# The second pass of an eight-layer hybrid block, rearranged into one long loop of mixing steps

### What does this kernel compute?

```python
def second_pass(x, w_qkv, w_o, log_p, log_a, w1, b1, w2, b2, W, b_lin):   # x: 512 x 128, for each sequence
    h = layer_norm(x)
    q, k, v = rope(h @ w_q), rope(h @ w_k), h @ w_v            # 16 heads of 64
    scores = einsum('bhid,bhjd->bhij', q, k) / 8
    kerple = -softplus(log_p) * log1p(softplus(log_a) * |i - j|)
    combined = concat([scores, kerple], heads)                  # 32 channels for each pair (i, j)
    refined = gelu(combined @ w1 + b1) @ w2 + b2                # 16 heads back
    p = softmax(where(j <= i, scores + kerple + refined, -inf)) # over j
    x = x + (p @ v) @ w_o
    return x + layer_norm(x) @ W + b_lin
```

### What does the change do?

The work of all stages is put into one list of 64 mixing steps per sequence, and each engine's program runs through that list. In the steps of block `ib` go: the exponentials four steps behind the Gelu, the divisions, the transposes of the first half of this block and of the second half of the block before, the value products and the output product of the block before (steps 5 and 7), the scores of the next block (from step 0, 3 or 4 on), and in blocks 2 and 3 the layer norm and the projections of the next sequence. Behind step 63 of a sequence stand the first block's scores of the next sequence, the rest of the last block's transposes, its value products, the next sequence's V, and the closing layer norm and linear map. All of this added work uses two PSUM banks in turn (`use`); the other six stay with the mixing steps. A start section ahead of the loop does the projections, V and first scores of sequence 0; the last pass through the loop does them once more for a sequence that isn't used (a copy of sequence 0's input). The projection's weights come in 10 pieces through a ring of 4. The first pass computes the same as before. The core of the diff:

```diff
+        class BankUses:
+            def __init__(self):
+                self.uses, self.count, self.table = [], dict(act=0, dve=0), {}
+            def add(self, key, emptied_by):
+                self.count[emptied_by] += 1
+                self.table[key] = (len(self.uses) % 2, emptied_by, self.count[emptied_by])
+                self.uses.append(key)
+            def bank(self, key):
+                return PS[:, self.table[key][0], :]
+            def emptied(self, key):
+                return self.table[key][2]
+        start_uses, body_uses = BankUses(), BankUses()
+        def emptied_by(ib, q, jb):
+            return "dve" if ib < 2 or (ib == 2 and jb == 0) else "act"
+        def tp_count(ib, q):
+            return 4 * sum(range(1, ib + 1)) + (q + 1) * (ib + 1)
+        def raw_block(a):
+            return (a + 1) % TT
+        SCORES_FROM = (0, 3, 4)
...
+            def use(uses, key, by):
+                uses.add(key, by)
+                if len(uses.uses) > 2:
+                    _, earlier_by, n = uses.table[uses.uses[-3]]
+                    pe.wait_ge(e_taken_act if earlier_by == "act" else e_taken_dve, n)
+                return uses.bank(key)
+            def features(uses, key, k):
+                for half in range(2):
+                    to = use(uses, (key, half), "act")
+                    for tt in range(2 * half, 2 * half + 2):
+                        pe.wait_ge(tr_in, TT * k + tt + 1)
+                        ins = nc.tensor.transpose(to[:, P * (tt % 2):P * (tt % 2 + 1)], XN[:, tt, :], ident)
+                    ins.then_inc(tr_psum, 1)
+            def piece_ready(m):
+                pe.wait_ge(e_w[m % 4], 16 * (m // 4 + 1))
...
+            def project(uses, n):
+                m = n // 2
+                if n == 0:
+                    pe.wait_ge(e_taken_act, uses.emptied(("x", 1)))
+                if n % 2 == 0:
+                    piece_ready(m)
+                for i in range(2):
+                    to = use(uses, ("qk", n, i), "dve")
+                    ins = mm(to, ring[:, m % 4, 256 * (n % 2) + P * i:256 * (n % 2) + P * (i + 1)], XT, start=True, stop=True)
+                ins.then_inc(e_qk, 1)
+            def values(uses, r):
+                if r < 2:
+                    piece_ready(8 + r)
+                to = use(uses, ("v", r), "act")
+                mm(to, tok(XT, r // 2), ring[:, r % 2, :], start=True, stop=True).then_inc(e_vp, 1)
+            def score(uses, a, h):
+                ib = raw_block(a)
+                if a == 3 and h == 0:
+                    pe.wait_ge(e_add, 16)
+                to = use(uses, ("score", a, h), "act")
+                rows_ = slice(64 * (h % 2), 64 * (h % 2) + 64)
+                mm(to[:, 0:P * (ib + 1)], QT[rows_, h // 2, P * ib:P * (ib + 1)], KT[rows_, h // 2, 0:P * (ib + 1)],
+                   start=True, stop=True).then_inc(e_sc, 1)
...
+            def transposed(ib, q, jbs):
+                for jb in jbs:
+                    if jb <= ib:
+                        to = use(body_uses, ("T", ib, q, jb), emptied_by(ib, q, jb))
+                        if jb == 0:
+                            pe.wait_ge(e_div, GROUPS * ib + 4 * q + 4)
+                            if q < 3:
+                                pe.wait_ge(e_zero, 3 * ib + q + 1)
+                        for g4 in range(4):
+                            ins = nc.tensor.transpose(to[:, P * g4:P * (g4 + 1)], mixed(ib, 4 * q + g4, P * jb, P * (jb + 1)), ident)
+                        ins.then_inc(e_tp, 1)
+            def attended(ib):
+                for by, sem_ in (("act", e_taken_act), ("dve", e_taken_dve)):
+                    emptied = [body_uses.emptied(("T", ib, 3, jb)) for jb in range(ib + 1) if emptied_by(ib, 3, jb) == by]
+                    if emptied:
+                        pe.wait_ge(sem_, max(emptied))
+                for j in range(2):
+                    to = use(body_uses, ("pv", ib, j), "act")
+                    for c in range(4 * j, 4 * j + 4):
+                        for a in range(2):
+                            o = to[64 * a:64 * a + E_HD, P * (c % 4):P * (c % 4 + 1)]
+                            for jb in range(ib + 1):
+                                ins = mm(o, V[:, jb, 2 * c + a, :], probs_T[:, jb, :, 2 * c + a], start=jb == 0, stop=jb == ib)
+                    ins.then_inc(e_pv, 1)
+            def output(ib):
+                to = use(body_uses, ("y", ib), "dve")
+                for c in range(8):
+                    if c % 4 == 0:
+                        pe.wait_ge(e_taken_act, body_uses.emptied(("pv", ib, c // 4)))
+                    ins = mm(to[:, 0:D], e_oT[:, P * c:P * (c + 1)], W["e_out"][:, D * c:D * (c + 1)], start=c == 0, stop=c == 7)
+                ins.then_inc(e_y, 1)
...
+            features(start_uses, "x", 0)
+            for n in range(16):
+                project(start_uses, n)
+            for r in range(8):
+                values(start_uses, r)
+            for h in range(E_HEADS):
+                score(start_uses, 3, h)
+            pe.drain().then_inc(sequence_ended, 1)
+            pe.wait_ge(sequence_go, PAIRS + 1)
+            with pe.Fori(0, B) as b:
+                mix(0)
+                mix(1)
+                for ib in range(TT):
+                    for g in range(GROUPS):
+                        n = GROUPS * ib + g
+                        if n + 2 < TT * GROUPS:
+                            mix(n + 2)
+                        mix_back(n)
+                        if ib and g in (1, 2):
+                            transposed(ib - 1, 2, range(2 * g - 2, 2 * g))
+                        if ib == 2 and g == 2:
+                            features(body_uses, "x", 0)
+                        if ib and g in (3, 4):
+                            transposed(ib - 1, 3, range(2 * g - 6, 2 * g - 4))
+                        if ib and g == 5:
+                            attended(ib - 1)
+                        if ib and g == 7:
+                            output(ib - 1)
+                        if ib < 3 and 0 <= g - SCORES_FROM[ib] < 8:
+                            score(body_uses, ib, 2 * (g - SCORES_FROM[ib]))
+                            score(body_uses, ib, 2 * (g - SCORES_FROM[ib]) + 1)
+                        if g in (9, 10):
+                            transposed(ib, 0, range(2 * g - 18, 2 * g - 16))
+                        if ib == 2 and g >= 12:
+                            project(body_uses, g - 12)
+                        if ib == 3 and g < 12:
+                            project(body_uses, 4 + g)
+                        if g in (13, 14):
+                            transposed(ib, 1, range(2 * g - 26, 2 * g - 24))
+                for h in range(8):
+                    score(body_uses, 3, h)
+                transposed(3, 2, range(4))
+                for h in range(8, 16):
+                    score(body_uses, 3, h)
+                transposed(3, 3, range(4))
+                attended(3)
+                for r in range(4):
+                    values(body_uses, r)
+                output(3)
+                for r in range(4, 8):
+                    values(body_uses, r)
+                features(body_uses, "out_x", 1)
...
+            def into_mixing_layout(a, ib, q):
+                for g in range(4 * q, 4 * q + 4):
+                    n = width(ib, g)
+                    sp.dma_start(mixed(ib, g, 0, n), raw[QROWS * g:QROWS * (g + 1), :, 0:n]).then_inc(e_dma[q], 16)
...
+            def sequence(b):
+                sp.wait_ge(e_copied, 1)
+                sp.dma_start(x_in, tokens(after_front[bass.ds(b + 1, 1)])).then_inc(x_loaded, 16)
+                for m in range(4):
+                    load_piece(m)
+                sp.wait_ge(e_taken_act, body_uses.emptied(("score", 0, 15)))
+                for q in range(4):
+                    into_mixing_layout(0, 1, q)
+                sp.wait_ge(e_taken_act, body_uses.emptied(("score", 1, 15)))
+                sp.wait_ge(e_pv, 2)
+                for q in range(4):
+                    into_mixing_layout(1, 2, q)
+                sp.wait_ge(e_taken_act, body_uses.emptied(("score", 2, 15)))
+                sp.wait_ge(e_pv, 4)
+                for q in range(2):
+                    into_mixing_layout(2, 3, q)
+                sp.wait_ge(e_tp, tp_count(2, 1))
+                into_mixing_layout(2, 3, 2)
+                load_later_piece(4)
+                sp.wait_ge(e_tp, tp_count(2, 2))
+                into_mixing_layout(2, 3, 3)
+                for m in range(5, 10):
+                    load_later_piece(m)
+                sp.wait_ge(e_taken_act, body_uses.emptied(("score", 3, 15)))
+                sp.wait_ge(e_pv, 6)
+                for q in range(4):
+                    into_mixing_layout(3, 0, q)
+                sp.wait_ge(x_done, 1)
+                sp.dma_start(tokens(out[bass.ds(b, 1)]), X).then_inc(out_stored, 16)
+                end_of(4)
...
+            def exponential(ib, g):
```

(135 more changed lines are left out.)

1600 lines of the change are left out of this document (781 added, 819 removed).

### What does the profiler show before the change?

One profiled execution on the slowest core, in us unless ns is written; L12 is line 12 of the kernel. 1 busy time (PEld: TensorE's weight loads), 2 busy tenths in 40 slices (PEclk: granted clock), 3 DMA queues, 4 the chain that ended last, 5 costly groups with the idle time before them and its releaser, 6 DMA issues.

```text
span 4587.9 us, 55676 instructions
## 1 busy us (share of the span) xinstructions
PE 3488.8 (76%) x19898; PEld 1810.3 (39%) x19898; DVE 2241.7 (49%) x6019; ACT 1674.8 (37%) x3845; POOL 1019.7 (22%) x1432
## 2 busy tenths in 40 slices
PE   5787677876787678778778778777688787787777
PEld 3444353434343344334243343334343342443433
DVE  4535745385617652673434534344443434345343
ACT  1243322342154224325424524335344254245243
POOL 0111411151024211252222122121121212221221
PEclk9797878887888779787987978978878878878788
DMA  2000000000000000001212111111212112021111
GB/s 79 5 1 1 5 5 1 1 0 10 1 1 0 6 0 1 0 30 29 51 33 42 34 34 40 36 47 34 53 22 50 37 31 49 32 42 34 34 40 36
DMA packets 88867, 113.25 MB, mean 25 GB/s; under 512 B 17121, under 2 KB 82657, under 8 KB 87138
## 3 DMA queue, kind: packets, MB, share of 16 engines
q1 hardware_dynamic: 88546, 109.18, 10.2%
HBM read 33.66 MB, written 4.19 MB: 8 GB/s over the span
## 4 chain that ended last, share of the span: by engine, by line
PE 44%; DVE 19%; SPq 11%; ACT 8%; issue 8%; DMA 5%; POOL 5%; DVEq 0%; POOLq 0%
SPq L381 11%; PE banks L1593 6%; DMA work<-work 4%; DVE work L982 4%; PE banks L1528 4%; PE banks L1366 4%; PE banks L1549 3%; ACT work L724 3%; PE banks L1507 3%; PE banks L1565 3%; PE banks L1508 3%; PE banks L1308 2%; DVE work L1155 2%; DVE work L1147 2%; PE banks L1379 2%
## 5 line engine op out<-in xcount | busy, mean ns | idle before, releaser
L509 POOL TENSOR_TENSOR work<-work,weights_e 128x224 f32<-128x224 f32 (+15 forms) x512 | 339.4, 665 | 1419.6 <-PE banks L1549 1419.5
L1549 PE MATMUL banks<-work,weights_e 32*64 32x32 f32 (+15 forms) x4096 | 416.7, 490 | 213.8 <-DMA work<-work 186.6
L719 ACT ACTIVATE work<-work 128x448 f32<-128x448 f32 (+15 forms) x512 | 334.5, 656 | 656.2 <-DVE work L1118 656.1
L1118 DVE TENSOR_TENSOR work<-banks,e_hidden_table 128x448 f32<-128x448 f32 (+15 forms) x512 | 366.8, 720 | 165.8 <-PE banks L1549 165.7
L1565 PE MATMUL banks<-work,weights_e 128*64 128x32 f32 (+15 forms) x2048 | 405.3, 482 | 45.6 <-ACT work L719 45.6
L1132 DVE CUSTOM_DVE_ANT_0 work<-banks,work 128x224 f32<-128x224 f32 (+15 forms) x512 | 225.9, 441 | 395.4 <-PE banks L1565 366.2
L1581 PE MATMUL banks<-weights_a,work 128*128 128x128 f32 x1280 | 283.5, 371 | 137.9 <-DVE work L1147 101.3
L1593 PE MATMUL banks<-work 128*64 128x128 f32 x2560 | 305.3, 402 | 6.6 <-ACT work L729 6.6
L1549 PEld LDWEIGHTS banks<-work,weights_e 32*64 32x64 f32 x4096 | 130.5, 156 | 455.5 <-DMA work<-work 231.8
L1160 DVE TENSOR_TENSOR work<-banks,work 128x128 f32<-128x128 f32 x32 | 9.3, 291 | 604.1 <-PE banks L1600 604.1
L1581 PEld LDWEIGHTS banks<-weights_a,work 128*128 128x128 f32 x1280 | 199.2, 180 | 231.5 <-issue 88.7
(11 more groups left out here) (267 smaller groups left out, 5986.4 us busy)
## 6 DMA issues: line engine op xcount, KB each, us to landing
work<-w_proj_dram SPq DMA_DIRECT2D x8, 2560.0 KB, 10.1
work<-work SPq DMA_DIRECT2D x32, 256.0 KB
work<-work SPq DMA_DIRECT2D x32, 240.0 KB
work<-work SPq DMA_DIRECT2D x32, 224.0 KB
work<-work SPq DMA_DIRECT2D x32, 208.0 KB
work<-work SPq DMA_DIRECT2D x32, 192.0 KB
work<-work SPq DMA_DIRECT2D x32, 176.0 KB
work<-work SPq DMA_DIRECT2D x32, 160.0 KB
```

Of the source, the lines that this page charges most:

```text
L509: G.tensor_tensor(f, f, e_bias_table[:, table_at(ib, g):table_at(ib, g) + w], ALU.add).then_inc(e_fk, 1)
L719: A(hid, hid, ACT.Gelu).then_inc(e_gelu, 1)
L1118: V_.tensor_tensor(e_hidden[:, n % 2, :, 0:w], PS[:, k:k + 2, 0:w], e_hidden_table[:, :, first:first + w], ALU.add).then_inc(e_hadd, 1)
L1549: ins = mm(PS[at:at + 64, 2 + 2 * (n % 2) + r // 2, 0:width(ib, g)], W["e_mix_scores"][rows_, 64 * r:64 * (r + 1)], f[rows_, :], start=Tru ...
```

### How fast was the old version?

| what | value |
|---|---|
| time, median of 3 | 4584.12 us |
| profiled execution: its own time / its span | 4589.62 us / 4587.9 us |
| PE, DVE, ACT, POOL busy, whole span | 3488.8 (76%), 2241.7 (49%), 1674.8 (37%), 1019.7 (22%) us |
| granted TensorE clock | 0.83 of full speed |
| ends of the first two sequences of the second pass (POOL L483) | at 2337.36 and 2654.22 us |
| PE in the stretch 2320 to 2670 us | 261.13 us of 350.00 |
| ACT in the same stretch | 131.91 us of 350.00 |
| PE waited for the rearranging DMAs, 8 sequences | 186.6 us |
| PE waited for the layer norms (DVE L1097) | 138.0 us |
| PE waited for division / copies in the transposes | 101.3 / 35.9 us |
| ACT copies of the transposes (L729), of the attended values (L735), of V (L700), of features (L693) | 66.0, 38.2, 38.2, 12.3 us |

### What happened to the run time?

Change in run time: +12.8%.

The changed kernel took 5169.34 us (median of 4 runs, 5166.14 to 5182.23) where the kernel before took 4583.35 us beside it: the ratio is 1.1279, with a 95% interval of 1.1255 to 1.1303. It is 586 us slower.

The account below looks back on a forecast made before the run. The prediction took ScalarE, working in order, as the bound, with a period of about 350 us against 321: 4584 + 8 x (350 - 321) = 4816, plus about 55 us for the start section, gives 4870 us, range 4720 to 5030.

Parts of the forecast that it names:

- The prediction's first step: ScalarE in the second pass: alternating Gelu and exponential makes about 108 table loads, 139 us per sequence instead of 11.
- ScalarE's total: ScalarE's work per sequence: table loads, 129 us of other work and ten more copies, 274 us, making it the bound.
- the prediction's sum: Second-pass period: ScalarE's work plus its idle time, about 350 us per sequence against 321 before.
- the wait of the copies: Mixing steps where ScalarE's copies wait for TensorE behind `mix back`: raises the period from 342 to about 350 us.
- The value products: ScalarE idle while TensorE forms them inside the steps: 7.43 us in one block, about 18 us over three.
- The tail: Behind step 63: last block's value products, layer norm, closing map and restart in series, ScalarE idle some 50 us.
- The start section: Ahead of the loop over sequences: adds about 55 us once.
- The overlap: Second pass: most waits for rearranging DMAs, layer norms and divisions leave the path, about 58 us per sequence.
- The strongest way to the other side: ScalarE's stalls in steps and tail overlap its table loads nearly fully: period about 300 us, time 4470 us; faster 0.10.

### Why the direction was right and the size was not

The prediction was 4870 us with a range of 4720 to 5030; the kernel took 5169.3 us, a loss of 586 us where 286 were forecast.

**The main cause is the switching of ScalarE's function table.** With the Gelu replaced by an exponential, so that 8 table loads are left in the loop, the changed kernel took 4665.7 us (one run) in place of 5169.3: 504 of the 586 us. The same replacement in the kernel before gave 46 us there (4542.0 us), so that 124 us of the 586 remain when neither kernel switches, and 462 us are the switches that the new order adds. The trace has 864 loads of 1.283 us where the kernel before had 64 for Gelu and exponential. The prediction's first step, that alternating Gelu and exponential makes 108 loads and 139 us of ScalarE's time per sequence, was right to the load: 864 / 8 = 108. So was ScalarE's total, put at 274 us and measured at 268.8 us in a period. A switch took about 1.32 us: a Gelu that ended its 0.36 us at 2530.80 was followed by a load of 1.283 us at 2530.82, and the next activation began at 2532.12. The Trainium skill, page "ScalarE: Activation LUTs", section "What ACT_TABLE_LOAD costs", gives about 1283 ns for a load and about 1380 ns more for a drain at each switch. The trace agrees with the load and shows no drain, and the measurement decides. The Trainium skill, same page, section "Table sets: the hidden batching unit", says that functions are loaded in named sets and not one by one. That Gelu and exponential lie in different ones is seen in this case by the load at each change between them.

**Where the prediction's sum failed: the wait of the copies.** It took ScalarE's 274 us and added 76 us in which ScalarE stands idle (18 for value products inside the steps, 50 for the tail behind the last step, 8 for copies that wait for TensorE behind `mix back`) and came to a period of 350 us. The trace has 381.2 us, with 112.4 us of idle time in the second period. ScalarE's waits inside the 64 steps of that period (us in total, times, the longest; L714 are the scores, L754 the transposes, L768 the value products):

```profile
ACT work L1260 <- PE banks L714: 26.7, 20, 4.8
ACT work L1274 <- PE banks L754: 26.0, 12, 5.7
ACT work L1282 <- PE banks L768: 17.4, 6, 4.7
```

The value products (the last line, 17.4 us) were well sized. The term that failed is the 8 us: the copies of scores and of transposes (the first two lines) wait 52.7 us. The tail was put too high and hid part of it, 36.2 us of idle time in place of 50. The prediction had named the wait for TensorE behind `mix back` but gave it 8 us without working it out, as if these copies were mostly ready when ScalarE comes to them. They aren't: TensorE forms a step's scores and transposes only behind that step's `mix back`, which waits for that step's Gelu, and ScalarE takes the copies ahead of the next Gelu. So in each such step ScalarE waits for TensorE and TensorE for ScalarE in turn. In block 0 of the second period the granted clock was 0.50 over all of its 53.2 us, and a pair of score matmuls took 1.21 us there. That the order alone makes these waits is not shown: with ScalarE's activation taken one step ahead of the copies the kernel took 5058.0 us and its period fell by 14.4 us, and other waits took the place of most of the rest.

**The start section was also undersized**: 55 us forecast, 85.9 measured. Its projections use two banks, so that TensorE waits for the rotary products of each; they take 46.6 us, where the kernel before needed 30.6 with four banks. The rest of the excess was not taken apart by a run; in the trace all 16 DMAs of the first block stand ahead of the loop, where the kernel before mixed while they were being issued.

These two terms, 31 us in each of 8 periods and 31 us once, are 280 of the 299 us by which the forecast was short.

**ScalarE is not the only bound.** The prediction's sum has no term for TensorE. In the second period TensorE was busy 269.7 us and ScalarE 268.8: ScalarE fills 84% of block 0, TensorE 81% of block 3. In the kernel before TensorE was busy 243 to 252 us in a period, at a mean granted clock of 0.82 to 0.85; here the clock is 0.75 to 0.76, and with the table switches removed it is 0.85 and TensorE's busy time 248.8 us. So part of what the loads cost may come by way of TensorE's clock: the 300 matmuls of block 1 took 50.8 us at 0.65 with the loads and 40.4 us at 0.86 without them. How much of the measured time that is, no run isolates.

**The overlap gave back nothing.** With the Gelu replaced in both kernels the period is 318.6 us in the new order and 314.9 us in the old. The 124 us between them are, by the spans, some 88 us of start section, 25 us in seven periods and 12 us in the last sequence. Even without its switches the new order is slower than the kernel before with all of its own (4665.7 against 4587.5 us).

**Waits and loads are not a sum.** Taking away the loads of a sequence, 138.6 us, shortened the period by 62.6 us; taking the exponentials four at a time, which leaves 32 loads and took 4859.6 us, gave 39 us for 97.5. In the narrow blocks ScalarE paces the steps and 63 to 66% of the loads' time shows (19.5 us of 30.8 in block 0, 23.7 of 35.9 in block 1). In block 3, whose 99.4 us hold 80.5 us of TensorE work, 2.6 of 35.9 us show. A model "busy time plus waits" would give 381.2 - 138.6 = 243 us for a period without loads, and 318.6 was measured: the waits grew into the room.

**What eats the overlap's gain, as far as it was found.** Two parts were measured. (1) The hand-off order: with ScalarE's activation taken one step ahead of the copies, the period fell by 14.4 us with the loads (2.6 us of this may be two loads fewer per sequence) and by 10.0 us without them. (2) GpSimd's rotary sum, 1.27 us, stands in front of the bias add that the next row maximum waits for: putting it one step later gave 10.0 us of each period, with block 3 down from 99.4 to 91.9 us. A third candidate, TensorE's clock, was not isolated: without loads block 0 is 28.9 us of TensorE work in 33.7 us, all of it at 0.50, but the kernel before has stretches at 0.50 too, and its mean is no higher than that of the version without loads. Why the earlier activation made block 3 longer (108.2 us against 99.4) stays open, as does the effect of (1) and (2) together. If both came in full, with no table switches, the period would be near 299 us, an estimate by subtraction and not a run; against the 314.9 us of the old order 8 of those would give about 130 us back, against 88 us for the start.

**The strongest way to the other side** was that ScalarE's waits would overlap its loads nearly fully, with a period of 300 us. That overlap is real: 55% of the loads' time didn't show when they were taken away. But what it left was a period of 381 us, since the waits themselves are longer than was seen.

### What carries over to other kernels?

Before functions of two table sets are interleaved, count the switches the new order makes and hold back one kind until several are ready: taking four exponentials at a time cost nothing but a changed order and gave back 310 of 586 us. When work is put into another loop's steps, draw for each engine the order of one step and look for an item that waits for a product made behind the very thing the engine did just before; each is a round trip per step, which the busy time of no engine shows (here 10 to 14 us of a period were got back by the order alone). And price the prologue: a section that was once inside each iteration and is now run once more outside costs its full serial time, here 86 us.

### What was not expected of the hardware?

No drain shows around a table load: activation, load and activation follow each other with gaps of 0.02 us, and each of the 864 loads took 1.283 us.

TensorE's clock can stay low while TensorE is busy most of the time. After the restart between two sequences the granted clock was 0.50 for the whole of block 0, 53.2 us in the changed kernel and 33.7 us without loads, though TensorE was busy 28.9 of those 33.7 us; in block 3 it was at 0.90 and 0.92. What makes the difference between the blocks was not tested. The page "TensorE: Matmul & The Clock Gate" of the Trainium skill, section "What's actually happening", names 1.2 and 2.4 GHz as the two levels of the clock. The granted clock agrees, at 0.50 in this block and at 1.00, for one, from 2480 to 2500 us of the kernel before.
